# A two-layer transformer kernel: second attention reordered over the engines, X of batch 0 reloaded inside the first FFN, new memory layout

**Trace summary.** The page is one execution under the profiler, slowest core; times in us unless marked ns, Lnnn a source line. Parts: engine busy times, 40 slices in busy tenths (PEclk is TensorE's granted clock), DMA queues, the critical chain, the costliest instruction groups (busy, mean ns, idle before and its releaser), DMA issues.

```text
span 1566.7 us, 23487 instructions
## 1 busy us (share of the span) xinstructions
PE 1324.6 (85%) x7698; PEld 1102.3 (70%) x7699; DVE 930.3 (59%) x2447; ACT 523.1 (33%) x1015; POOL 514.1 (33%) x370
## 2 busy tenths in 40 slices
PE   8988898524399999999994998888896269999997
PEld 4566457314399999999994465665565269999996
DVE  3476557789766665766664177767766833333332
ACT  2322232110055546546541211111110045555553
POOL 1001000106755555655542022222222433333332
PEclk9998899665589999999997998999997579999998
DMA  6003001400034424443326400000000431212220
GB/s 225 1 1 108 1 0 50 140 0 0 15 95 98 94 42 99 93 96 68 72 28 182 206 0 27 28 27 27 27 28 27 187 107 32 38 30 35 38 31 11
DMA packets 81084, 94.55 MB, mean 60 GB/s; under 512 B 24608, under 2 KB 72240, under 8 KB 78720
## 3 DMA queue, kind: packets, MB, share of 16 engines
q1 hardware_dynamic: 43584, 67.49, 12.3%
q0 software_dynamic: 37440, 26.30, 10.5%
HBM read 64.22 MB, written 30.29 MB: 60 GB/s over the span
## 4 chain that ended last, share of the span: by engine, by line
PE 54%; issue 29%; DVE 10%; POOL 4%; DMA 1%; DVEq 0%; SPq 0%; POOLq 0%; ACT 0%
PE bank L1631 12%; PE bank L1804 9%; PE bank L1646 9%; PE bank L1827 9%; PE bank L1651 4%; PE bank L1680 3%; DVE hot_lo L1091 2%; DVE count_out L1008 1%; PE bank L1759 1%; POOL rstd L467 1%; PE bank L1763 1%; PE bank L1613 1%; PE bank L1684 1%; DVE stat L854 1%; PE bank L1689 1%
## 5 line engine op out<-in xcount | busy, mean ns | idle before, releaser
L467 POOL TENSOR_TENSOR rstd<-var_eps,half 128x4 f32<-128x4 f32 x48 | 52.2, 1087 | 546.9 <-DVE var_eps L865 546.9
L544 POOL DMA_INDIRECT acc_dram<-y_out,slot_tok x72 | 146.6, 2036 | 74.2 <-DVE y_out L1173 54.2
L729 ACT ACTIVATE hid_hi<-bank,b_now 128x342 fp32r<-128x342 f32 x192 | 105.3, 548 | 182.2 <-PE bank L1631 182.2
L1154 DVE TENSOR_TENSOR hid_lo<-hid,hid_hi 128x342 fp32r<-128x342 f32 x192 | 98.1, 516 | 84.9 <-ACT hid L733 83.9
L1804 PE MATMUL bank<-oT,w_now 128*128 128x128 f32 x1248 | 147.8, 277 | 0.0
L1804 PEld LDWEIGHTS bank<-oT,w_now 128*128 128x128 f32 x1248 | 144.7, 194 | 0.1
L1646 PE MATMUL bank<-w_hi,hid_hi 128*114 128x256 f32 x576 | 141.0, 284 | 0.0
L1827 PE MATMUL bank<-e_w,o_midT 128*128 x624 | 141.0, 379 | 0.0
L1646 PE MATMUL bank<-w_lo,hid_hi 128*114 128x256 f32 x576 | 139.3, 280 | 0.0
L1631 PE MATMUL bank<-pT_hi,w_hi 128*128 128x342 f32 x384 | 125.7, 327 | 2.9 <-DVE pT_lo L1126 2.9
L788 ACT ACTIVATE o_midT<-bank,o_b 128x128 f32<-128x128 f32 x312 | 85.2, 383 | 128.5 <-DVE o_b L1393 123.3
(11 more groups left out here) (305 smaller groups left out, 2682.1 us busy)
## 6 DMA issues: line engine op xcount, KB each, us to landing
w_raw<-L_ffn_w_in SPq DMA_DIRECT2D x16, 1024.0 KB, 7.4
e_w<-ew_in SPq DMA_DIRECT2D x16, 1024.0 KB, 15.0
norm_dram<-xn SPq DMA_DIRECT2D x8, 512.0 KB, 3.0
acc_dram<-X SPq DMA_DIRECT2D x8, 512.0 KB, 3.8
feat_dram<-feat_n SPq DMA_DIRECT2D x8, 512.0 KB, 3.0
y_dram<-X SPq DMA_DIRECT2D x8, 512.0 KB, 3.9
X<-L_attn_x_in SPq DMA_DIRECT2D x1, 2048.0 KB, 17.0
X<-acc_dram SPq DMA_DIRECT2D x1, 2048.0 KB, 14.0
```

The source lines that it names most:

```text
L544: nc.gpsimd.indirect_dma_start(out=acc_dram, out_offset=bass.IndirectOffsetOnAxis(ap=slot_tok[0:RB, blk // NB0, blk % NB0:blk % NB0 + 1], ...
L729: nc.scalar.activation(hid_hi[:, m], bank[2 + m % 4][:, 0:RN], ACT.Gelu, bias=b1_now[:, v, m:m + 1]).then_inc(hid_hi_made, 1)
L1154: nc.vector.tensor_tensor(hid_lo[:, m], hid[:, m % 4], hid_hi[:, m].bitcast(f32), ALU.subtract).then_inc(hid_lo_made, 1)
```

**Old kernel.**

| | before |
|---|---|
| median of 3 runs | 1568.12 us (1566.1 to 1568.88) |
| profiled execution | 1568.5 us, span 1566.7 us |
| TensorE busy | 1324.6 us (85%) |
| VectorE busy | 930.3 us (59%) |
| ScalarE busy | 523.1 us (33%) |
| GpSimd busy | 514.1 us (33%) |
| granted TensorE clock, mean | 0.899 |

**Computes.**

```python
# layer 0, FFN: each expert takes its 513 best tokens of each batch row
out = jnp.zeros_like(x).at[b_idx, sel_idx].add(gated)
x = x + gb * out
# layer 1
h = _layernorm(x) * (1 + ca) + sa
q = _mlp(h, W1q, b1q, W2q, b2q)          # gelu(h @ W1 + b1) @ W2 + b2
k = _mlp(h, W1k, b1k, W2k, b2k)
v = _mlp(h, W1v, b1v, W2v, b2v)
scores = jnp.einsum('bid,bjd->bij', q, k) / scale * mask     # causal, no softmax
out = jnp.einsum('bij,bjd->bid', scores, v)
x = x + ga * (_layernorm(out) * ln_w + ln_b)
feats = _layernorm(x) * (1 + cb) + sb
x = x + gb * _L1_ffn_ref(feats, ...)     # one expert per token, by feats @ centroids.T
```

**Modification.** ScalarE takes the evictions of q and the modulation of the transposed X from VectorE. VectorE takes the three large operations of a step from GpSimd (X plus the bias row, `feat * gb`, its sum into X). Within a step VectorE evicts v ahead of the apply of the next group's norm, and applies the norm of the features behind the first tile of the loop. The weights of the attention are loaded behind the last split of the FFN's weights. X of batch 0 is reloaded when the last run but one of the FFN has scattered (the last run holds only tokens of batch 1), and the statistics of group 0 are computed inside the last run. For this, tiles that are written earlier lie elsewhere in the memory; that part of the diff is left out.

```diff
@@ SyncE
-            sp.wait_ge(f_made, NB0 * E)
+            sp.wait_ge(w_lo_made, 4 * E)
             for a, n in enumerate("qkv"):
...
-            for u in range(2):
-                sp.wait_ge(scattered[u], 16 * JB * E * JB // 2)
             for n, (g0, g1) in enumerate(PARTS):
+                if n == 0:
+                    sp.wait_ge(scattered[0], 16 * JB * RUNS // 2)
+                    sp.wait_ge(scattered[1], 16 * JB * (RUNS // 2 - 1))
+                if g0 == GB:
+                    sp.wait_ge(scattered[1], 16 * JB * RUNS // 2)
                 sp.dma_start(X[:, g0 * GT:g1 * GT], acc_v[:, g0 * GT:g1 * GT]).then_inc(x_back[n], 16)
+            sp.wait_ge(f_made, NB0 * E)
             for e in range(E):
                 sp.dma_start(e_w1[:, e], d['ew1'][:, e]).then_inc(ew1_in, 16)
@@ GpSimd
                     blk = q * JB + j
+                    if blk == E * NB0 - 1:
+                        reciprocal_root(pool, NL0 + 1)
                     pool.wait_ge(f_made, blk + 1)
...
             def pool_step(g, u=None):
-                n_x, n_next, n_f, n_out = norms(g)
-                if n_x is not None:
-                    reciprocal_root(pool, n_x + 1)
-                if n_next is not None:
-                    reciprocal_root(pool, n_next + 1)
-                if n_x is not None:
-
-                    h = g - 1
-                    pool.wait_ge(xn_made, GT * (n_x + 1))
-                    nc.gpsimd.tensor_tensor(feat_gb[:], feat[:], all_tiles(l1_row(h // GB, 4)), ALU.mult).then_inc(fg_step, 1)
-                    pool.wait_ge(fg_step, 2 * h + 1)
-                    reciprocal_root(pool, n_f + 1)
-                    nc.gpsimd.tensor_tensor(x_of(h), x_of(h), feat_gb[:], ALU.add).then_inc(fg_step, 1)
-                if n_next is not None:
-                    add_ln_bias(g + 2, n_next, (g + 2) // GB)
-                if not (isinstance(g, int) and g == G):
-                    reciprocal_root(pool, n_out + 1)
+                last = isinstance(g, int) and g == G
+                for n in norms(g)[:3] if last else norms(g):
+                    if n is not None:
+                        reciprocal_root(pool, n + 1)
@@ ScalarE
                 for m in range(K):
+                    act.wait_ge(q2_ready, K * g + m + 1)
+                    nc.scalar.activation(aqT[:, s, m], bank[m][:], ACT.Identity, bias=a_bias[:, 3, m:m + 1], scale=Q_SCALE).then_inc(q2_made, 1)
+                for m in range(K):
                     act.wait_ge(k2_ready, K * g + m + 1)
...
+            def modulate_x(g, b):
+                for k in range(K):
+                    act.wait_ge(aT_ready, K * g + k + 1)
+                    nc.scalar.activation(aT[:, k], bank[k][:], ACT.Identity, scale=mod_col[:, 1, 1, k, bass.ds(b, 1)],
+                                         bias=mod_col[:, 1, 0, k, bass.ds(b, 1)]).then_inc(aT_made, 1)
+
+            act.wait_ge(mod_step, 6)
+            modulate_x(0, 0)
+            act.wait_ge(l_row_step, 7)
+            act.wait_ge(f_made, NB0 * E)
             mid_and_k(0, 0)
+            modulate_x(1, 0)
...
+                if norms(g)[1] is not None:
+                    modulate_x(g + 2, (g + 2) // GB)
@@ VectorE, FFN runs
+                            if last and n_last(s, j):
+                                next_layer_rows()
+                                dve.wait_ge(x_back[0], 16)
+                                ln_stats(tiles_of(0), NL0)
                             y = bank[6 + (JB * s + j) % 2][0:RB, 0:C]
                             dve.wait_ge(f_ready, n + 1)
@@ VectorE, start of the second attention
-            dve.wait_ge(x_back[0], 16)
-            layer_norm(tiles_of(0), xa_tiles, NL0)
-            modulate_x(0, 0)
+            ln_apply(tiles_of(0), xa_tiles, NL0)
+            add_ln_bias(0)
             dve.wait_ge(x_back[1], 16)
-            layer_norm(tiles_of(1), xa_tiles, NL0 + 1)
-            q_done(0, 0)
+            layer_norm(tiles_of(1), xa_tiles, NL0 + 1, before=(aT_ready, K))
+            add_ln_bias(1)
+            nc.vector.memset(state[:, 0], 0.0).then_inc(l_row_step, 1)
             v_done(0, 0)
-            modulate_x(1, 0)
+            dve.wait_ge(keep_made, 5)
+            for u in range(2):
+                dve.wait_ge(scattered[u], 16 * JB * RUNS // 2)
@@ VectorE, a step
-                if ahead:
-                    q_done(g + 1, 1 - u)
                 if n_next is not None:
                     if isinstance(g, int) and g < 2:
                         dve.wait_ge(x_back[2 + g], 16)
-                    layer_norm(tiles_of(g + 2), xa_tiles, n_next)
+                    ln_stats(tiles_of(g + 2), n_next)
+                if n_x is not None:
+
+                    nc.vector.tensor_tensor(feat_gb[:], feat[:], all_tiles(h, 4), ALU.mult).then_inc(fg_step, 1)
+                    dve.wait_ge(fg_step, 2 * h + 1)
+                    nc.vector.tensor_tensor(x_of(h), x_of(h), feat_gb[:], ALU.add).then_inc(fg_step, 1)
                 if ahead:
                     v_done(g + 1, 1 - u)
+                if n_next is not None:
+                    ln_apply(tiles_of(g + 2), xa_tiles, n_next, before=(aT_ready, K * (g + 2)))
+                    add_ln_bias(g + 2)
                 if n_x is not None:
-                    layer_norm(feat_tiles, [feat_n[:, j] for j in range(GT)], n_f, before=(feat_stored, 16 * h))
+                    ln_stats(feat_tiles, n_f)
+
+                def feat_done():
+                    if n_x is not None:
+                        ln_apply(feat_tiles, [feat_n[:, j] for j in range(GT)], n_f, before=(feat_stored, 16 * h))
...
                     nc.vector.tensor_tensor(state[:, (j + 1) % 2], bank[5][:].rearrange("p (k c) -> p k c", k=K), state[:, j % 2], ALU.add).then_inc(state_made, 1)
-                    if j == 1 and n_next is not None:
-                        modulate_x(g + 2, (g + 2) // GB)
+                    if j == 0:
+                        feat_done()
@@ VectorE, routing of the second FFN: a wait for the stored features, moved
+            dve.wait_ge(feat_stored, 16 * G)
             nc.vector.tensor_tensor_scan(upto[:].rearrange("p e t -> p (e t)"), restart[:].rearrange("p e t -> p (e t)"),
...
-            dve.wait_ge(feat_stored, 16 * G)
             nc.vector.tensor_reduce(slot_free[:], beyond[:], AX.X, ALU.add).then_inc(s_step, 1)
```

More of the change, by code:

```diff
@@ L183, in program @@
         l0f.close()
[L187 to L228, removed]
+        l1w = ExitStack()
+        a_w1 = sb("a_w1", [P, 3, K, C], on=l1w)
+        a_w2 = sb("a_w2", [P, 3, K, C], on=l1w)
+        b2v_row = sb("b2v_row", [P, C], on=l1w)
+        ln_rows = sb("ln_rows", [P, 2, C], on=l1w)
+        causal = sb("causal", [P, P], on=l1w)
+        cent = sb("cent", [P, K, E], on=l1w)
+        a_bias = sb("a_bias", [P, 5, K], on=l1w)
+        keep = sb("keep", [P, G], on=l1w)
+        l1w.close()
         l1r = ExitStack()
@@ L242, in program @@
         w1_now = sb("w1_now", [P, 2, K, F])
+        e_w1 = sb("e_w1", [P, E, K, F])
+        l1a = ExitStack()
+        midT = sb("midT", [P, 3, K, GN], on=l1a)
+        score = sb("score", [P, 2, P], on=l1a)
+        xa = sb("xa", [P, GT, C], on=l1a)
+        aT = sb("aT", [P, K, GN], on=l1a)
+        aqT = sb("aqT", [P, 2, K, GN], on=l1a)
+        akT = sb("akT", [P, 2, K, GN], on=l1a)
+        ak_tok = sb("ak_tok", [P, 2, K, GT, P], on=l1a)
+        av_tok = sb("av_tok", [P, 2, GT, C], on=l1a)
+        state = sb("state", [P, 2, K, C], on=l1a)
+        a_out = sb("a_out", [P, GT, C], on=l1a)
+        feat = sb("feat", [P, GT, C], on=l1a)
+        feat_n = sb("feat_n", [P, GT, C], on=l1a)
+        l_row = sb("l_row", [P, B, 2, C], on=l1a)
+        feat_gb, featT = a_out, aT
+        l1a.close()
+        e_w2 = sb("e_w2", [P, E, M, C])
+        in_tile = sb("in_tile", [P, E, T])
+        upto = sb("upto", [P, E, T])
+        place = sb("place", [P, T, E])
+        beyond = sb("beyond", [P, NB1, E])
+        place_of = sb("place_of", [P, T])
+        row_of, block_of = sb("row_of", [P, T]), sb("block_of", [P, T])
+        n_blocks, blocks_upto, blocks_before = sb("n_blocks", [P, E]), sb("blocks_upto", [P, E]), sb("blocks_before", [P, E])
+        sb("gap", [P, 80])
+        alpha = sb("alpha", [P, T])
+        alpha_rest = sb("alpha_rest", [P, T])
+        top_rank = sb("top_rank", [P, T])
+        best = sb("best", [P, T])
+        tie = sb("tie", [P, T, E])
+        hot = sb("hot", [P, T, E])
+        restart = sb("restart", [P, E, T])
         bank = [ctx.enter_context(nc.psum_tensor(f"bank{i}", [P, 512], f32)) for i in range(8)]
@@ L310, in program @@
         PARTS = ((0, 1), (1, 2), (2, GB), (GB, G))
+        RUNS = JB * E
+        assert (JB - 1) * RN >= CAP
         def wait(eng, s, v):
@@ L462, in l1_row @@
             return src[:, bass.ds(b, 1)]
+        Q_SCALE = 1.0 / float(np.sqrt(np.float32(C * 512)))
         def reciprocal_root(pool, n):
@@ L553, in _ @@
                     scatter(q - 1)
-            scatter(JB * E - 1)
```

(58 more changed lines are left out.)

**Outcome.** Change in run time: -3.4%.

| | before | after |
|---|---|---|
| median | 1567.11 us (4 runs) | 1513.14 us (4 runs) |
| ratio to before | | 0.966, 95% interval 0.9634 to 0.9687 |
| span of the profiled execution | 1566.7 us | 1509.9 us |
| TensorE busy | 1324.6 us (85%) | 1310.3 us (87%) |
| VectorE busy | 930.3 us | 898.5 us |

The kernel is 54.0 us faster by the medians, 56.8 us by the two spans.

A forecast was written before the change was run, and what follows sets the result against it. The prediction took TensorE to set the end of the second attention, with the gap before it. 1568 - 16.5 (gap) - 26.6 (waits) - 7 (last steps and clock) = 1518 us, between 1507 and 1532.

The forecast's parts named there:

- The gap: TensorE's 19.3 us of idleness before the second attention: reloading X of batch 0 one run earlier removes some 16.5 us.
- the end of the waits: In the second attention's steps, TensorE's waits for `state` (19.8 us) and `av_tok` (6.8 us) should vanish: 26.6 us.
- the term for the clock: 7 us added for the last steps and for TensorE's clock, which is low behind the waits.
- the cause named first for the waits: VectorE's applies are slow while GpSimd adds into X: four took 5.35 us, against 1.38 us with GpSimd idle.
- The reload: X reloaded after the last run but one, whose last scatter lands 8.5 us after issue; group 0's X at about 835.
- The statistics: Group 0's statistics fit in before the first FFN's last block, so the first transposes can follow at about 840.
- The prediction named the order too: In a step, the change also puts `av_tok` and `state` ahead of the applies; no separate size given.
- The deduction of 0 to 3 us for remaining waits: 0 to 3 us taken off the gain for waits of TensorE that remain.
- the three wide operations: Three 1,024-element operations per step handed to VectorE, estimated at about 1.2 us each.
- The other outcome that the prediction allowed, 1573 us: Applies slow for another reason, VectorE carrying 0.7 us more per step, X landing no earlier: about 1573 us; slower 0.03.

**Why the prediction was right.**

The time, 1513.1 us, lies in the range of 1507 to 1532, 4.9 us under the forecast of 1518. The gap and the end of the waits came in near the sizes forecast, the term for the clock was too small, and the cause named first for the waits is one of three that the runs show. That the terms still fit is partly luck: in the profiled executions the gap and the first projection gave 15.9 us for 16.5, the idle time in the steps 24.5 for 26.6, the clock 9.8 for 7, and the misses cancel. The 6.7 us on top of these lie ahead of the last scatters and behind the fifth step.

The main cause of the outcome is that VectorE now hands over v and the scaled `state` before TensorE comes to them; the earlier start of the attention, 15.9 us with its first projection, is next to it. Before, VectorE evicted v behind the apply of one norm and scaled `state` behind the applies of two. In five steps of the second attention (a step goes through one group of four tiles) TensorE waited 26.6 us for these two tiles and ran at a mean granted clock of 0.92. After, the five steps took 188.2 us instead of 222.4. The table has what each part of the change to a step does to them. The wide operations are the three of 128 x 1,024 that move to VectorE, and the evictions are those of q and of the transposed X, which move to ScalarE. All kernels but the one before reload X early. The third column is when `state` is ready, in us from the start of a step's projection; where TensorE doesn't wait for it, it comes to `state` at 26.7 to 27.4. The last column has the medians; beside the runs of the middle five rows the kernel before took 1563.8 to 1564.4 us.

| changed in a step | five steps | `state` ready | kernel |
|---|---|---|---|
| nothing (the kernel before) | 222.4 us | 32.0 | 1567.1 us |
| wide operations alone | 208.7 us | 29.4 to 29.6 | 1536.2 us |
| evictions alone | 208.7 us | 28.8 to 30.1 | 1536.9 us |
| both moves, order of before | 188.4 us | 26.8 to 27.7 | 1516.2 us |
| order alone | 188.8 us | 24.0 to 24.1 | 1516.4 us |
| order and evictions | 188.2 us | 22.0 to 22.1 | 1514.5 us |
| all (the kernel after) | 188.2 us | 23.2 to 23.5 | 1513.1 us |

So there are two ways to the same end: scale `state` ahead of the features' apply and evict v ahead of the next group's, or shorten the work in front of them by both moves. Either alone gives all but 0.6 us of what the five steps gave; one move without the other leaves 12 to 13 us of the waiting. The change does both, and once the order is changed the moves bring only these 0.6 us. The 3 us between the order alone and the kernel after, by the medians, lie mostly outside the five steps.

Point by point:

- That some 16.5 us of the gap go, because X can be reloaded behind the last run but one. It gave 14.9 us, and 1.0 us in the first projection. Two details were off. The reload was issued 5.5 us after that run's last scatter, not 8.5. The statistics did not fit in before the last block: with the products for the attention's norm rows ahead of them they held its eviction up by 2.1 us. And 4.3 us came with loading the attention's weights and norm rows earlier, which the prediction had not priced: with X reloaded late, but these early, TensorE's idle time was 15.05 us instead of 19.3.
- That both waits come late because VectorE's applies are slow beside GpSimd, and vanish since VectorE gains at least 4 us a step. VectorE's busy time fell by 5.2 us a step, the collision is real (5.36 us for four applies beside GpSimd's adds, 1.38 us without), and in the old order both moves together made `state` ready about 5 us earlier and left 0.9 us of waiting in five steps. So the mechanism works. It is not what the kernel after needed: with the order alone, the next group's apply still took 3.33 us and TensorE waited for neither tile. The prediction named the order too, but as an addition. And the collision is not the whole cause: before, the two sets of applies lost 6.0 us a step to it, but moving the wide operations puts 3.7 us of work back in front of `state`, which came only 2.4 us earlier, and 12.7 us of waiting stayed. With the order of before no run took the collision away without giving VectorE this work, so what the slow applies alone are worth is not shown.
- That 7 us come from the last steps and TensorE's clock. That term was too small: in the five steps alone the matmuls took 9.8 us less busy time at a granted clock of 0.97. Idle time fell by 24.5 us, near the 26.6 us of waits. The deduction of 0 to 3 us for remaining waits was not needed: neither wait remains, and the 3.9 us of idle time left are other, short ones.
- That the three wide operations cost VectorE about 1.2 us each: they took 1.22 and 1.23 us.

The other outcome that the prediction allowed, 1573 us, needed applies that stay slow for a reason other than GpSimd. They took 1.37 us.

What stays open: 3.5 us of the profiled execution behind the fifth step, which not every execution has; the kernel with none of the three parts but the early reload, and the one with the order and the wide operations but not the evictions, which were not run; and the new places in memory, which no run put back.

**What to carry to other kernels.**

When a fast engine waits for a slower one in a fixed sequence, look first at what stands in front of the awaited result in the slower engine's program, and move that behind it: here reordering alone gave what moving seven operations a step to other engines gave (188.8 and 188.4 us for five steps), with no work saved. A wide operation on GpSimd and a VectorE apply cost each other nothing if they don't meet, so check in the timeline whether they overlap before moving either, and count what the move puts on the late engine: 6.0 us of slow applies went, 3.7 us of operations came. And price an end of waiting on TensorE with the clock behind it: 24.5 us less idle time brought another 9.8 us.

**What the runs showed of the hardware that was not expected.**

- In the collisions between GpSimd and VectorE shown here the engine that came second paid. Four applies of 128 x 256 on VectorE went from 1.38 to 5.36 us beside two adds of 128 x 1,024 on GpSimd, one right behind the other, the first of which had started 0.14 us before them; the adds took 2.34 and 2.40 us, and 2.34 us alone. In the kernel after it is the other way round: GpSimd's root over 128 x 4, 1.01 to 1.25 us elsewhere in its five steps, took 1.92 us when VectorE's multiply of 128 x 1,024 had started 0.16 us before it, as in this step:

```profile
955.01 1.22 DVE L1266 TENSOR_TENSOR a_out<-feat,row 128x1024 f32<-128x1024 f32 x1
955.17 1.92 POOL L480 TENSOR_TENSOR rstd<-var_eps,half 128x4 f32<-128x4 f32 x1 [4.52 <-DVE var_eps L867]
```

- A scatter with addition of 114 rows of 1 KB let its waiter go 8.5 us after its issue when weights were being loaded beside it, and after 5.5 and 5.6 us, in two other kernels, when they had been loaded earlier.
- With neither wait left in the steps, TensorE's mean granted clock still fell in every other one: of the same work, the step from 940.54 took 36.63 us at 1.00 and the next 38.32 us at 0.96.
